# Loading and splitting the weights of a fused decoder layer: another order, three staging places, and the high parts on ScalarE

## What was changed

The weights are taken in another order: `f1` and `f2` first, then those with shifts or bias rows, and `wv0`, `wq0`, `wo0` last. There is a third staging place, in `q0T`. ScalarE makes the high parts (a weight without a gain in one copy, one with a gain in one activation for each 128 rows), VectorE the low parts. The parts of `f2` are stored while the next weights come in; those of `wo0` are stored too but stay in `tail_h` and `tail_l`, so the load ahead of the first `wo` product is left out, and GpSimd waits for the stores only ahead of its first load behind that product. `wk0`, `ck`, `x1` and the bias rows are loaded later, under semaphores of their own, and the first waits of VectorE and TensorE are for four small tiles and no longer for seven.

```diff
@@ -349,6 +349,7 @@
         shift = probs0[:, 1, 0:3 * KT].rearrange("p (g k) -> p g k", k=KT)
         bias = probs0[:, 2, 0:6 * KT].rearrange("p (g k) -> p g k", k=KT)
         stage_w = [probs1[:, 4 * i:4 * i + 4, :].rearrange("p a b -> p (a b)") for i in range(2)]
+        stage_w += [tile[:].rearrange("p k q -> p (k q)") for tile in (q0T,)]
 
         full = [sem(f"full{i}") for i in range(RINGS["bank"])]
         free = [sem(f"free{i}") for i in range(RINGS["bank"])]
@@ -367,10 +368,11 @@
         x1_ready, xr_ready = sem("x1_ready"), sem("xr_ready")
         y_ready, y_stored = sem("y_ready"), sem("y_stored")
         parts_out, summed_up = sem("parts_out"), sem("summed_up")
+        plain_in, rows_in = sem("plain_in"), sem("rows_in")
         tail_in = {"wo": sem("wo_in"), "f2": sem("f2_in")}
-        w_in = [sem("w_in0"), sem("w_in1")]
-        w_free = [sem("w_free0"), sem("w_free1")]
-        w_hi, w_bias = sem("w_hi"), sem("w_bias")
+        w_in = [sem(f"w_in{i}") for i in range(3)]
+        w_free = [sem(f"w_free{i}") for i in range(3)]
+        w_hi, w_bias, rows_spread = sem("w_hi"), sem("w_bias"), sem("rows_spread")
         consts_in, consts_made, consts_ready = sem("consts_in"), sem("consts_made"), sem("consts_ready")
         bias_products, bias_read, setup_step = sem("bias_products"), sem("bias_read"), sem("setup_step")
 
@@ -381,15 +383,23 @@
         out_v = out.rearrange("b (t p) c -> b p t c", p=P)
 
 
-        WEIGHTS = [("wq0", 0, None), ("wv0", None, None), ("f1", 3, 2),
-                   ("mq", 1, 0), ("mk", 1, 0), ("mv", 1, 0), ("cq", 2, 1), ("cv", None, None),
-                   ("mp", None, None), ("cp", None, None), ("wo0", None, None), ("f2", None, None)]
+        WEIGHTS = [("f1", 3, 2), ("f2", None, None), ("mq", 1, 0), ("mk", 1, 0), ("mv", 1, 0), ("cq", 2, 1),
+                   ("cv", None, None), ("mp", None, None), ("cp", None, None), ("wv0", None, None), ("wq0", 0, None),
+                   ("wo0", None, None)]
+
+        MULTIPLIED = [n for n, _, s in WEIGHTS if s is not None or n in ("f2", "mp", "cp")]
 
         BIAS = {"mq": 0, "mk": 1, "mv": 2, "cq": 3}
 
         def staged(i):
             rows, cols = w[WEIGHTS[i][0]].shape
-            return stage_w[i % 2][:, 0:rows // P * cols].rearrange("p (k n) -> p k n", n=cols)
+            return stage_w[i % 3][:, 0:rows // P * cols].rearrange("p (k n) -> p k n", n=cols)
+
+
+        def pieces(i):
+            n, g, _ = WEIGHTS[i]
+            tiles = w[n].shape[0] // P
+            return [slice(0, tiles)] if g is None else [slice(k, k + 1) for k in range(tiles)]
 
         def hidden_rows(k):
 
@@ -448,33 +458,33 @@
 
         @block.sync
         def _(sp):
-            small = [(gain, "gains"), (shift, "shifts"), (bias, "biases"), (bias_h[:], "f1b"), (wk0[:], "wk0"),
-                     (wck[:], "ck")]
-            for tile, n in small:
-                src = w[n]
-                if n in ("wk0", "ck"):
-                    src = src.rearrange("(k p) n -> p k n", p=P)
-                sp.dma_start(tile, src).then_inc(consts_in, 16)
-            sp.dma_start(row[:, :, :], w["rows"].unsqueeze(0).to_broadcast([P, 3, C])).then_inc(consts_in, 16)
-            for i, (n, _g, _s) in enumerate(WEIGHTS):
-                if i >= 2:
-
-                    sp.wait_ge(w_free[i % 2], i // 2)
-                    sp.wait_ge(w_bias, i - 1)
-                sp.dma_start(staged(i), w[n].rearrange("(k p) n -> p k n", p=P)).then_inc(w_in[i % 2], 16)
-            sp.dma_start(xin[:], x_v[0]).then_inc(x_in, 16)
-            sp.dma_start(x1[:], x_v[0]).then_inc(xres_in, 16)
-            sp.dma_start(cin[0:S, :], ctx[0]).then_inc(c_in, 16)
-
-            def store_parts(n, value):
+            small = [(gain, "gains"), (shift, "shifts"), (bias, "biases")]
+
+            def store_parts(n):
                 i = [m for m, _, _ in WEIGHTS].index(n)
-                sp.wait_ge(w_free[i % 2], i // 2 + 1)
+                sp.wait_ge(w_free[i % 3], i // 3 + 1)
                 sp.dma_start(parted[n][0], tail_h[:].bitcast(F32)).then_inc(parts_out, 16)
                 sp.dma_start(parted[n][1], tail_l[:].bitcast(F32)).then_inc(parts_out, 16)
-                sp.wait_ge(parts_out, value)
-
-            store_parts("wo0", 32)
-            store_parts("f2", 64)
+
+            sp.dma_start(bias_h[:], w["f1b"]).then_inc(consts_in, 16)
+            for tile, n in small:
+                sp.dma_start(tile, w[n]).then_inc(consts_in, 16)
+            for i, (n, _g, _s) in enumerate(WEIGHTS):
+                if i >= 3:
+                    sp.wait_ge(w_free[i % 3], i // 3)
+                    sp.wait_ge(w_bias, i - 2)
+                sp.dma_start(staged(i), w[n].rearrange("(k p) n -> p k n", p=P)).then_inc(w_in[i % 3], 16)
+                if n == "f2":
+                    sp.dma_start(row[:, :, :], w["rows"].unsqueeze(0).to_broadcast([P, 3, C])).then_inc(rows_in, 16)
+                if n == "cq":
+                    store_parts("f2")
+            sp.dma_start(xin[:], x_v[0]).then_inc(x_in, 16)
+            sp.dma_start(cin[0:S, :], ctx[0]).then_inc(c_in, 16)
+            for tile, n in ((wk0, "wk0"), (wck, "ck")):
+                sp.dma_start(tile[:], w[n].rearrange("(k p) n -> p k n", p=P)).then_inc(plain_in, 16)
+            sp.dma_start(x1[:], x_v[0]).then_inc(xres_in, 16)
+            store_parts("wo0")
+
             def run(order, c, batch):
                 for step in order:
                     b, u, n = batch[stage_of(step)], c.next(step), step[0]
@@ -532,9 +542,6 @@
                 n = "wo0" if kind == "wo" else "f2"
                 nc.gpsimd.dma_start(tail_h[:], parted[n][0]).then_inc(tail_in[kind], 16)
                 nc.gpsimd.dma_start(tail_l[:], parted[n][1]).then_inc(tail_in[kind], 16)
-
-            pool.wait_ge(parts_out, 64)
-            load_parts("wo")
 
             def run(order, c, batch):
                 for step in order:
@@ -565,6 +572,8 @@
                         later += [st[0] for st in c.after if st[0] in ("wo", "f2")]
 
                         nc.gpsimd.tensor_tensor(passed[:], minus_half[:], minus_half[:], ALU.mult)
+                        if isinstance(b, int):
+                            pool.wait_ge(parts_out, 64)
                         if later and not (later[0] == "wo" and ("norm", 2, 1) in c.after):
                             load_parts(later[0])
 
@@ -686,6 +695,19 @@
                             for s, v, _ in c.of[st]["bank"]:
                                 act.wait_ge(free[s], v)
 
+
+            act.wait_ge(consts_in, 16 * 4)
+            for i, (n, g, s) in enumerate(WEIGHTS):
+                act.wait_ge(w_in[i % 3], 16 * (i // 3 + 1))
+                if n == "wo0":
+                    act.wait_ge(parts_out, 32)
+                src = staged(i)
+                for k in pieces(i):
+                    if g is None:
+                        nc.scalar.copy(wh[n][:, k, :], src[:, k, :]).then_inc(w_hi, 1)
+                    else:
+                        nc.scalar.activation(wh[n][:, k, :], src[:, k, :], ACT.Copy,
+                                             scale=gain[:, g, k.start:k.stop]).then_inc(w_hi, 1)
             act.wait_ge(consts_ready, 1)
             nc.scalar.preload_act_table_set("natural_log_exp_and_others")
             orders(act, run)
@@ -701,7 +723,7 @@
                 ins.then_inc(setup_step, 1)
                 dve.wait_ge(setup_step, steps[0])
 
-            dve.wait_ge(consts_in, 16 * 7)
+            dve.wait_ge(consts_in, 16 * 4)
             dve.wait_ge(consts_made, 9)
 
             evens = ident[:, :].rearrange("p (g e d) -> p e g d", e=2, d=D1)
@@ -711,26 +733,16 @@
             done(nc.vector.tensor_reduce(z[:, 0, 0:H], rows_of, AX_XY, ALU.add))
             done(nc.vector.tensor_copy(head_of32[:], z[:, 0, 0:H]))
             for i, (n, g, s) in enumerate(WEIGHTS):
-                if n == "f2":
-                    dve.wait_ge(parts_out, 32)
-                dve.wait_ge(w_in[i % 2], 16 * (i // 2 + 1))
                 src = staged(i)
-                for k in range(src.shape[1]):
-                    if g is None:
-                        nc.vector.tensor_copy(wh[n][:, k, :], src[:, k, :]).then_inc(w_hi, 1)
-                    else:
-                        nc.vector.tensor_scalar(wh[n][:, k, :], src[:, k, :], gain[:, g, k:k + 1], None,
-                                                ALU.mult).then_inc(w_hi, 1)
-                count = sum(w[m].shape[0] // P for m, _, _ in WEIGHTS[:i + 1])
-                dve.wait_ge(w_hi, count)
-                for k in range(src.shape[1]):
-                    scale = 1.0 if g is None else gain[:, g, k:k + 1]
+                dve.wait_ge(w_hi, sum(len(pieces(j)) for j in range(i + 1)))
+                for k in pieces(i):
+                    scale = 1.0 if g is None else gain[:, g, k.start:k.stop]
                     ins = nc.vector.scalar_tensor_tensor(out=wl[n][:, k, :], in0=src[:, k, :], scalar=scale,
```

(24 more changed lines are left out.)

## The program it belongs to

```python
def _L0(x, ctx):                       # x (64,256,256), ctx (64,77,256)
    n = x * rsqrt(mean(x*x) + 1e-6) * norm_w
    q, k, v = n @ wq, ctx @ wk, ctx @ wv
    return x + softmax(q k^T) v @ wo

def _L1(x_e, x):
    a = _ln(x, ln1_g, ln1_b)
    x = x + _mha(a, a, mq, mk, mv, causal=True) @ m_proj_w + m_proj_b
    x = x + _mha(_ln(x, ln2_g, ln2_b), x_e, cq, ck, cv, causal=False) @ c_proj_w + c_proj_b
    return x + relu(_ln(x, ln3_g, ln3_b) @ f_w1 + f_b1) @ f_w2 + f_b2
```

## Baseline

| what | value |
|---|---|
| time, median of 3 | 5213.09 us (5211.11 to 5215.39) |
| time of the profiled execution | 5211.49 us, span 5209.5 us |
| granted TensorE clock, mean | 0.991 |
| busy share of the span | PE 96%, PEld 79%, DVE 58%, ACT 79%, POOL 13% |
| 0 to 76 us: busy | PE 24.75, DVE 38.40, ACT 1.28, POOL 5.53 us |
| 0 to 76 us: DMA share, rate | 0.52, 181 GB/s |
| 66 to 76 us: PE busy, granted clock | 0.00 us, 0.50 |
| 76 to 90 us: granted clock | 0.70 |

### One profiled run, no edit

The page is one execution under the profiler, slowest core; times in us unless marked ns, Lnnn a source line. Parts: engine busy times, 40 slices in busy tenths (PEclk is TensorE's granted clock), DMA queues, the critical chain, the costliest instruction groups (busy, mean ns, idle before and its releaser), DMA issues.

```text
span 5209.5 us, 148797 instructions
## 1 busy us (share of the span) xinstructions
PE 5002.7 (96%) x49240; PEld 4126.1 (79%) x49240; DVE 3042.4 (58%) x7975; ACT 4133.3 (79%) x17025; POOL 698.6 (13%) x1229
## 2 busy tenths in 40 slices
PE   5999999999999999999999999999999999999996
PEld 4788888888888888878888888888888888788885
DVE  4565566556556556556656656655655665565553
ACT  1788888888888888888888888888888888888884
POOL 0011111111111111111111111111111111111110
PEclk9999999999999999999999999999999999999997
DMA  3121121121121121121121121221211211211211
GB/s 126 41 76 67 53 76 62 56 78 62 56 78 62 56 78 62 56 78 57 61 78 48 70 78 44 74 78 42 76 69 51 76 62 56 78 62 56 78 58 37
DMA packets 101702, 339.85 MB, mean 65 GB/s; under 512 B 8752, under 2 KB 66928, under 8 KB 68080
## 3 DMA queue, kind: packets, MB, share of 16 engines
q0 software_dynamic: 36864, 268.45, 14.0%
q1 hardware_dynamic: 64496, 68.39, 4.0%
HBM read 315.84 MB, written 20.97 MB: 65 GB/s over the span
## 4 chain that ended last, share of the span: by engine, by line
PE 51%; ACT 30%; issue 9%; DVE 8%; DMA 1%; DVEq 0%; ACTq 0%; POOL 0%; PEldq 0%; SPq 0%; PEld 0%; POOLq 0%
ACT ps L597 23%; PE ps L979 7%; PE ps L981 6%; PE ps L980 6%; PE ps L1160 5%; PE ps L1068 4%; PE ps L1177 4%; PE ps L1149 3%; DVE negmax L808 3%; PE ps L1138 2%; PE ps L1111 2%; PE ps L1126 2%; PE ps L1144 2%; ACT k0bd L577 2%; ACT probs L577 2%
## 5 line engine op out<-in xcount | busy, mean ns | idle before, releaser
L597 ACT ACTIVATE ps<-ps,negmax 128x77 f32<-128x77 f32 (+2 forms) x6144 | 2057.9, 365 | 309.8 <-DVE negmax L808 308.2
L597 ACT ACTIVATION_READ_ACCUMULATOR ps<-ps,negmax 128x1 f32 x6144 | 1454.8, 243 | 0.8
L808 DVE TENSOR_REDUCE negmax<-ps 128x4 f32<-128x308 f32 (+2 forms) x1792 | 923.9, 563 | 228.7 <-PE ps L1078 90.7
L979 PE MATMUL ps<-tail_h,coTh 128*128 128x256 f32 x2048 | 593.5, 290 | 3.4 <-DVE coTl L908 2.8
L528 POOL TENSOR_TENSOR small<-small 128x1 f32<-128x1 f32 (+1 forms) x448 | 256.5, 573 | 2500.8 <-DVE small L785 2274.1
L803 DVE TENSOR_TENSOR zTl<-ps,zTh 128x256 fp32r<-128x256 f32 x512 | 210.8, 422 | 623.6 <-ACT zTh L577 623.4
L980 PE MATMUL ps<-tail_l,coTh 128*128 128x256 f32 x2048 | 572.7, 280 | 0.0
L981 PE MATMUL ps<-tail_h,coTl 128*128 128x256 f32 x2048 | 571.5, 279 | 0.0
L671 ACT ACTIVATE probs<-ps 128x512 f32<-128x512 f32 x768 | 398.8, 616 | 131.1 <-PE ps L1149 131.1
L979 PEld LDWEIGHTS ps<-tail_h,coTh 128*128 128x128 f32 x2048 | 385.1, 188 | 42.4 <-issue 34.8
L980 PEld LDWEIGHTS ps<-tail_l,coTh 128*128 128x128 f32 x2048 | 385.9, 188 | 0.0
(11 more groups left out here) (200 smaller groups left out, 12295.6 us busy)
## 6 DMA issues: line engine op xcount, KB each, us to landing
tail_h<-parted_wo POOLq DMA_DIRECT2D x64, 1024.0 KB, 5.2
tail_l<-parted_wo POOLq DMA_DIRECT2D x64, 1024.0 KB, 7.1
tail_h<-parted_f POOLq DMA_DIRECT2D x64, 1024.0 KB, 5.1
tail_l<-parted_f POOLq DMA_DIRECT2D x64, 1024.0 KB, 7.0
xin<-x_dram SPq DMA_DIRECT2D x64, 256.0 KB, 2.9
x<-x_dram SPq DMA_DIRECT2D x64, 256.0 KB, 2.7
out<-xr SPq DMA_DIRECT2D x64, 256.0 KB, 2.2
cin<-ctx_dram SPq DMA_DIRECT2D x64, 77.0 KB
```

Of the source, the lines that this page charges most:

```text
L597: ins = nc.scalar.activation(scores, scores, ACT.Exp, bias=negmax[w][:, t, h:h + 1], accum_out=sums[w][:, t, h:h + 1])
L808: nc.vector.tensor_reduce(dst, bank(s)[:, 0:heads * width].rearrange("p (h k) -> p h k", h=heads), AX_X, ALU.max, negate=True).then_inc(ma ...
L979: pe.matmul(o, lh, rh, start=first, stop=False)
```

## Timing with the edit

The edit hardly moved the run time (-0.44%).

The changed kernel takes 5188.75 us (median; 5185.72 to 5194.24) against 5212.86 us before (5211.11 to 5215.39): 24.1 us less by the medians. The ratio is 0.9956, with a 95% interval of 0.9945 to 0.9967, so the change is faster by 0.44%, clear of the noise. The profiled executions have spans of 5185.8 and 5209.5 us, 23.7 us apart.

A forecast was written before the change was run, and what follows sets the result against it. The setup's chain of waits through transfers, shift products and VectorE was taken to bound GpSimd's first root, TensorE the loop. Root from 75.2 to 56.5 us saves 18.7: 5213.1 - 18.7 = 5194.4 us; predicted 5194.5, range 5188 to 5203.

The forecast's parts named there:

- the end of the setup was made of waits for stores: End of the setup: two stores of parts, 6.00 and 6.01 us, during which the engines stand still, go off the path.
- VectorE's high parts leave the path: Setup: the high parts on VectorE go off the path to GpSimd's first root; no separate size given.
- last bias product done: Setup: five small weights and the 2 MB store of f2's parts in the same queue bring it to about 39 us.
- wo0 issued: Setup: wv0, wq0 and wo0 follow the last bias product, the last of them issued at about 40 us.
- high and low part: wo0's ScalarE copy, four times 612 ns, and VectorE low part, two times 1283 ns, in series, done at 52 us.
- constants and statistics: End of the setup, behind wo0's low part: they add 4.5 us, so the root starts at 56.5 us.
- The round trips of the small weights: Setup loads of five small weights: round trips of about 2 us.
- the flight of wo0: Last setup load: issued at about 40, landing taken as 47 us, from two queued megabytes that ran 8.86 us.
- everything behind the root would stay as it was: Behind the setup: the change acts only ahead of the first batch element; the 61 TensorE-limited loop turns keep their instructions.
- TensorE's standstill ahead of its first product would cost the same: TensorE stood still ahead of its first product before too, so its low clock there was expected to cost the same.

## Review

### Why the prediction was right, and where its sum was short

The forecast was 5194.5 us, in a range of 5188 to 5203; measured were 5188.75 us, 24.1 us less than before where 18.7 had been forecast. The median is inside the range by 0.75 us only, and three of its six executions are under 5188. Of the 5.4 us that the sum was short, 1.8 are in the setup (20.5 us saved and not 18.7), 3.2 behind it, and 0.4 are the difference between 24.1 us by the medians and 23.7 by the two profiled spans.

**The main cause.** The setup ends 20.5 us earlier: GpSimd's first root, on which the first normalisation of x waits, starts at 54.73 and not at 75.24 us, and that is 20.5 of the 23.7 us between the two profiled spans. It has three sources, put in one after another. The first brings 12.3 us (root at 62.90 with two places and both parts on VectorE): the new order with f2's parts stored among the loads, wo0's parts left in place, the short first loads, and one instruction for each part of a weight without a gain. The third staging place brings 5.8 us more (57.06). ScalarE's high parts bring the last 2.3 us. The split depends on the order in which they are put in: with two places ScalarE's high parts made the root 1.25 us later (64.15 against 62.90), and the kernel took 5201.7 us and not 5190.4.

Within the first source the order and the reload were tried one by one, in the changed kernel: f2 next to last again made the root 7.0 us later, the wait and the reload put back 4.9 us. The 7.0 us hold one thing that isn't a transfer: with f2's product right behind f1's, TensorE's clock was at its upper level for three of the four small shift products, which took 1.02 us each; with f2 next to last again, all four took 1.84 us. What this is worth by itself, the short first loads (the first weight landed at 7.67 us and not at 12.98) and the longer instructions weren't tried alone.

**That the end of the setup was made of waits for stores: right in the main.** Before, the transfers of the two stores of parts stood on the path for 6.00 and 6.01 us. Only behind the first did the engines that split weights stand still. Beside the second, VectorE made the constants and the statistics, 4.0 us of work:

```profile
68.00 1.02 DVE L757 TENSOR_SCALAR kbias<-probs,small 128x2 f32<-128x2 f32 x4
...
71.41 0.16 DVE L782 SCALAR_TENSOR_TENSOR small<-small,mv 128x2 f32<-128x2 f32 x1
```

After the change these 4.0 us stand bare between the last low part and the root, which the sum had counted (4.5). With the wait for wo0's store and the reload put back into the changed kernel, the root came at 59.66 us, 4.9 us later. With f2 taken next to last again, ScalarE stood for 13.4 us until f2's store had landed, and the root came 7.0 us later. The Trainium skill, "DMA: Bandwidth & Descriptors", section "Rules for kernel authors", says to issue a transfer early, compute, and wait on its semaphore late; the 7.0 us agree with that.

**That VectorE's high parts leave the path: right in the changed kernel, for 2.3 us.** The sum had counted ScalarE only where it is in series, in the last weight, and had set the rest of VectorE's time at nothing. With ScalarE's high parts alone in the old kernel the root came 1.9 us later and the time was 5216.0 us, not told apart from before, though 11.4 us of work had left VectorE (busy for 26.95 us of the setup and not for 38.40).

**The terms of the sum.** Forecast and measured: f1 landed 8 and 7.67; shift product done 15 and 14.6; bias copies done 17.5 and 17.2; f2 product done 22 and 22.9; last bias product done 39 and 40.7; wo0 issued 40 and 40.79; wo0 landed 47 and 46.5; high and low part 5.0 and 4.2 us; constants and statistics 4.5 and 4.0 us; root 56.5 and 54.73. The round trips of the small weights had been put at about 2 us, and `mk` and `mv` took 2.7. The largest miss is the flight of wo0, 5.7 us where 7 had been taken from a load with another megabyte ahead of it; the later issue took 0.8 us of that back, so the near hit at 46.5 is in part luck. Next is the high part: four times 612 ns, of a 77x512 copy out of PSUM, had been taken for 128x2048, and one instruction of that size took 1.90 us on ScalarE; a low part took 2.29 us and not two times 1283 ns. One 128x512 high part took 0.62 us on ScalarE in the changed kernel; four of those would be 2.48 us, so by an estimate some 0.2 us of each don't grow with its size, and scaling a short instruction's mean up counts them several times.

**The step that failed: that everything behind the root would stay as it was.** The sum had put it at nothing, and it holds 3.2 of the 23.7 us. Two items in it can be named. The kernel before has two turns of 80.22 and 80.24 us among turns of 78.68, 3.1 us in all, where the issue of the 114th and 226th load of parts on GpSimd is late by 2.3 us. With one pair of loads fewer these turns are gone; with the pair put back they came again, as turns of 81.7 and 80.3 us. Against that, an ordinary turn of the changed kernel is about 0.05 us longer, which over 61 turns takes nearly all of it back: the loop as a whole differs by 0.3 us. Why a turn takes 78.63 us in one kernel and 78.74 in another stays open. ScalarE's high parts were put alone into the kernel before, and the turn took 78.70 us against 78.68, so they don't do it by themselves; together with the rest of the change they may, as the changed kernel and three variants of it with the high parts on ScalarE have 78.72 to 78.74 us, and two variants with them on VectorE 78.63 and 78.68.

The remaining 2.9 us are in the first turns and in the drain, and stretches of the low clock come with differences of that size. From the root to the first store, the changed kernel with wo0's parts reloaded took 176.1 us at a mean granted clock of 0.94, and the one with f2 next to last 181.6 us at 0.91; the code there is the same but for the pair of loads, which stands ahead of the root. The windows view of the two, in that order:

```profile
59.70:235.80 176.10, 151.50 (x1373) 124.40 (x1377) 80.85 (x210) 123.16 (x500) 15.01 (x26) 0.94 0.13 44
```

```profile
61.70:243.30 181.60, 156.90 (x1376) 127.92 (x1380) 80.96 (x210) 123.69 (x500) 15.05 (x26) 0.91 0.10 36
```

The drain took 150.4 us at 0.82 in the changed kernel and 153.2 us at 0.80 in the one with two places. Before the change, however, it took 152.9 us at the same 0.82 as after it, so the clock doesn't explain the 2.5 us of the drain by its mean; where in the drain the low level falls wasn't tried. Which execution is looked at matters too: the six of the changed kernel spread over 8.5 us, with mean clocks of 0.990 in those near 5186 us and 0.988 in those near 5194. The Trainium skill, "TensorE: Matmul & The Clock Gate", section "Part 1: The HAM clock gate", says that the moment at which the clock rises under steady work differs by some 500 ns either way from run to run. The mean clocks fit that in kind; 8.5 us are far more than one such shift, and where the clock rose in the other five executions isn't recorded.

**That TensorE's standstill ahead of its first product would cost the same.** From the root to the first store the changed kernel took 178.8 us at a mean clock of 0.93, the kernel before 179.2 at 0.92, though TensorE had stood still for 15.6 us and for 15.1 us ahead of its first product. In the first 30 us behind the root the mean clock was 0.82 against 0.79 before. So that step held for this pair, as far as one execution of each shows; over all eight kernels the stretch took 175.9 to 181.6 us.

### What to carry to other kernels

In a setup, ask what the last instruction waits for and put what must be stored and waited for first, so that its transfers run among the later loads; here that, one reload left out, shorter first loads and fewer, longer instructions made 12.3 of 20.5 us. A further staging place was worth more (5.8 us) than a second engine for the arithmetic (2.3 us), because the path ran through the reuse of places and not through an engine's busy share.

The second engine paid only with the third place: with two places it cost 1.25 us at the root, as the high part of a 128x2048 weight took 1.90 us on it and 1.22 on the first one, and in no pair of kernels did it make the whole time shorter (5188.75 against 5186.5 us with three places, 5201.7 against 5190.4 with two, 5216.0 against 5212.4 in the old kernel).

Gains of a few microseconds in a setup of 75 have to be read as a mark in the trace: turns of a loop that differ by 0.1 us, and the places of the low clock, move the whole time by as much.

### What the runs showed that was not expected

- GpSimd's issue of a load is late by 2.28 us at the 114th and by 2.29 us at the 226th load of parts, 112 apart, in all three kernels that load wo0's parts in the setup (256 loads in all), and no load is late in the five that don't (254). The turn grows by 1.5 to 3.0 us. What stalls it the trace doesn't show. In the five, these two loads are issued without a delay, and 14.6 us of idle time follow them.
- One queue serves loads and stores: the 0.25 MB load of `cv` took 8.0 us behind 2 MB of stores, and those of `mk` and `mv`, with no store ahead of them, 2.7 us.
- The same work takes different times by engine: the 128x2048 high part took 1.90 us on ScalarE and 1.22 us on VectorE. The low part took 2.29 us on VectorE.
